# Moments of x taken by ScalarE, PE work spread over steps, and a reordered start of a Mamba and mixture-of-experts kernel

## What was changed

- The moments of `x` for sequences 2 to 7 are no longer taken by VectorE at step 0 of the body before. ScalarE takes them a body sooner, as sums at step 7 and as squares at step 13; GpSimd makes mean and scale from them at steps 10 and 14. `x` is loaded two sequences ahead.
- The normalisation moves from step 1 to 0, its transpose from 2 to 1, and the convolution, before two quarters at step 3 and one each at 4 and 5, to one quarter at each of steps 2 to 5. The Silu block of ScalarE moves from step 5 to 6.
- Group sums move from steps 2, 6, 10, 14 to 1, 6, 12, 15.
- The transpose of the second norm goes through `bank[1]` at step 12 in place of `bank[0]` at step 11. The scatter moves from steps 4 and 6 to 2 and 3.
- At the start the taps come as one row, spread over partitions by two matmuls against a row of ones, in place of a load of 128 x 1024. The relu of the first softplus stays in PSUM, and the order of four operations changes.

```diff
+SUM_AT = (6, 12, 15)
...
+        tap_row, ones_row = y[0:1, :, :].rearrange("p h t -> p (h t)"), dt[1][0:1, 0, 0:P]
...
-                if not last:
-                    load_x(b + 1, 1 - p)
+                if b + 2 < NB:
+                    load_x(b + 2, p)
...
+            sp.dma_start(tap_row, pack_d[0:1, FIRST_TAP:TAPS_END]).then_inc(tap_row_loaded, 16)
             sp.dma_start(pack[:, 0:FIRST], pack_d[:, 0:FIRST]).then_inc(first_loaded, 16)
-            sp.dma_start(pack[:, FIRST:TAPS_END], pack_d[:, FIRST:TAPS_END]).then_inc(taps_loaded, 16)
+            sp.dma_start(pack[:, FIRST:FIRST_TAP], pack_d[:, FIRST:FIRST_TAP]).then_inc(taps_loaded, 16)
             sp.dma_start(pack[:, TAPS_END:], pack_d[:, TAPS_END:]).then_inc(rest_loaded, 16)
+            load_x(1, 1)
...
-                    pe.wait_ge(dt_read, 2)
+                    pe.wait_ge(dt_ready, 1)
...
-                    pe.wait_ge(dt_read, 2 * n + 1)
+                    pe.wait_ge(dt_read, 2 * n - 1)
...
-                    pe.wait_ge(bcT_ready, n + 1)
+                    pe.wait_ge(xcT_ready, 2 * n + 2)
                 else:
-                    pe.wait_ge(q_read, 2 * NB)
                     pe.wait_ge(xn2T_ready, t)
                 for j in range(TILES):
-                    last = nc.tensor.transpose(bank[0][:, j * P:(j + 1) * P], row[:, j, 0:DM], ident)
+                    last = nc.tensor.transpose(bank[1][:, j * P:(j + 1) * P], row[:, j, 0:DM], ident)
...
-            def turn_bc(n, t):
+            def turn_bc(n):
                 pe.wait_ge(bcmul_ready, n + 1)
-                if t is not None:
-                    pe.wait_ge(xn2T_ready, t + 1)
...
-                    if s % 4 == 2 and (s >= 4 or not first) and not (last and s == 14):
-                        add_group(*((b, s // 4 - 1) if s >= 4 else (b - 1, GROUPS - 1)))
+                    if s == 1 and not first:
+                        add_group(b - 1, GROUPS - 1)
+                    if s in SUM_AT and not (last and s == SUM_AT[-1]):
+                        add_group(b, SUM_AT.index(s))
...
-                    if n is not None and s == 2:
+                    if n is not None and s == (2 if first else 1):
                         turn_xn(n)
-                    if n is not None and s == 3:
-                        conv_proj(n, 0, 0)
-                        conv_proj(n, 0, 1)
-                    if n is not None and s in (4, 5):
-                        conv_proj(n, 1, s - 4)
+                    if n is not None and s in (2, 3, 4, 5):
+                        conv_proj(n, (s - 2) // 2, s % 2)
...
-                    if t is not None and s == (9 if last else 11):
-                        turn_xn2(t, n)
                     if n is not None and s == 11:
                         turn_xc(n, 1)
                     if n is not None and s == 12:
-                        turn_bc(n, t)
+                        turn_bc(n)
+                    if t is not None and s == (9 if last else 12):
+                        turn_xn2(t, n)
...
+            pe.wait_ge(tap_row_loaded, 16)
+            pe.wait_ge(ones_row_ready, 1)
+            for i in range(2):
+                nc.tensor.matmul(dv[i][0][:, :], ones_row, tap_row[:, i * L:(i + 1) * L], start=True,
+                                 stop=True).then_inc(taps_spread, 1)
...
+            def unused(h, j):
+                return square[1][:, h, j * P:(j + 1) * P]
+            def sums1(n, p):
+                act.wait_ge(x_loaded, 16 * (n + 1))
+                if n > 2:
+                    act.wait_ge(mean1_ready, n - 2)
+                for j in range(TILES):
+                    last = nc.scalar.activation(unused(0, j), x_in[p][:, j, :], ACT.Copy, accum_out=sum1[:, j:j + 1])
+                last.then_inc(sum1_ready, 1)
+            def squares1(n, p):
+                act.wait_ge(mean1_ready, n - 1)
+                if n > 2:
+                    act.wait_ge(part1_ready, n - 2)
+                for j in range(TILES):
+                    last = nc.scalar.activation(unused(1, j), x_in[p][:, j, :], ACT.Square, bias=neg_m1[:, j:j + 1],
+                                                accum_out=sq_sum1[:, j:j + 1])
+                last.then_inc(square1_ready, 1)
...
-                    if n is not None and s == 1:
+                    if n is not None and s == (1 if first else 0):
                         normalise(n, 1 - p)
                     if first and s == 2:
                         nc.scalar.preload_act_table(ACT.Silu)
                         silu_z(0, 0, 0)
                         silu_z(0, 0, 1)
                         nc.scalar.preload_act_table_set(EXP_LN)
-                    if n is not None and s == 2:
+                    if n is not None and s == (2 if first else 1):
                         copy_xnT(n)
-                    if n is not None and s == 5:
+                    if n is not None and s == 6:
                         nc.scalar.preload_act_table(ACT.Silu)
                         silu_x(n, 0)
                         silu_x(n, 1)
...
                         normalise2(t)
                     if n is not None and s == 11:
                         copy_bcT(n)
-                    if t is not None and s == (9 if last else 11):
+                    if last and s == 9:
                         copy_xn2T(t)
                     if n is not None and s == 10:
                         softplus_exp(n)
...
                         copy_xcT(n, 1 - p, 1)
                     if n is not None and s == 12:
                         copy_bc(n)
+                        if t is not None:
+                            copy_xn2T(t)
+                    if b + 2 < NB and s == 7:
+                        sums1(b + 2, p)
+                    if b + 2 < NB and s == 13:
+                        squares1(b + 2, p)
...
-                nc.vector.tensor_scalar(relu_p[:, h, :], bank[h][:, :], dt_b[:, h:h + 1], 0.0, ALU.add,
-                                        ALU.max).then_inc(dt_read, 1)
+                nc.vector.tensor_scalar(bank[h][:, :], bank[h][:, :], dt_b[:, h:h + 1], 0.0, ALU.add,
+                                        ALU.max).then_inc(relu_first, 1)
             def dt_of_first(h):
                 dve.wait_ge(log_ready if h else log_first, 1)
-                dve.wait_ge(dt_read, h + 1)
-                nc.vector.tensor_tensor(dt[0][:, h, :], soft[:, h, :], relu_p[:, h, :],
+                dve.wait_ge(relu_first, h + 1)
+                nc.vector.tensor_tensor(dt[0][:, h, :], bank[h][:, :], soft[:, h, :],
                                         ALU.add).then_inc(dt_ready if h else dt_first, 1)
...
-                    if n is not None and s == 0:
-                        statistics(n, q)
+                    if first and s == 0:
+                        statistics(1, 1)
...
-            nc.vector.tensor_tensor(w_taps[:, :, :], w_taps[:, :, :],
-                                    w_in[:, 0:DI].unsqueeze(1).to_broadcast([P, TAPS, DI]),
-                                    ALU.mult).then_inc(w_taps_ready, 1)
+            for i in range(2):
+                dve.wait_ge(taps_spread, i + 1)
+                nc.vector.tensor_tensor(w_taps[:, 2 * i:2 * i + 2, :],
+                                        dv[i][0][:, :].rearrange("p (k d) -> p k d", k=2),
+                                        w_in[:, 0:DI].unsqueeze(1).to_broadcast([P, 2, DI]),
+                                        ALU.mult).then_inc(w_taps_ready, 1)
...
             relu_of_first(0)
+            turned_first(1)
             dt_of_first(0)
-            turned_first(1)
             relu_of_first(1)
...
+            def mean_1(n):
+                pool.wait_ge(sum1_ready, n - 1)
+                pool.wait_ge(xn_ready, n)
+                nc.gpsimd.tensor_tensor(neg_m1[:, :], sum1[:, :], const("minus_per_col"), ALU.mult).then_inc(mean1_ready, 1)
             def rstd(n):
-                pool.wait_ge(mv1_ready, n + 1)
-                nc.gpsimd.tensor_tensor(var1[:, :], mv1[:, :, 1], const("eps"), ALU.add).then_inc(var1_ready, 1)
-                if not early(n):
-                    pool.wait_ge(xn_ready, n)
-                nc.gpsimd.tensor_tensor(neg_m1[:, :], mv1[:, :, 0], const("minus_one"), ALU.mult)
+                if n < 2:
+                    pool.wait_ge(mv1_ready, n + 1)
+                    nc.gpsimd.tensor_tensor(var1[:, :], mv1[:, :, 1], const("eps"), ALU.add).then_inc(var1_ready, 1)
+                    if n:
+                        pool.wait_ge(xn_ready, n)
+                    nc.gpsimd.tensor_tensor(neg_m1[:, :], mv1[:, :, 0], const("minus_one"), ALU.mult)
+                else:
+                    pool.wait_ge(square1_ready, n - 1)
+                    nc.gpsimd.tensor_tensor(var1[:, :], sq_sum1[:, :], const("per_col"), ALU.mult).then_inc(part1_ready, 1)
+                    pool.wait_ge(part1_ready, n - 1)
+                    nc.gpsimd.tensor_tensor(var1[:, :], var1[:, :], const("eps"), ALU.add).then_inc(var1_ready, 1)
...
```

(46 more changed lines are left out.)

## The program it belongs to

```python
x = x + mamba(layernorm(x))            # x: (8, 512, 128) f32
x = x + moe(layernorm(x))
# mamba: xz = x @ in_proj.T + b; x_in, z = split(xz)              256 + 256 channels
#   xc = silu(causal_conv(x_in, 4 taps) + conv_b)
#   dt_low, B, C = split(xc @ x_proj.T)                           64 + 16 + 16
#   dt = softplus(dt_low @ dt_w.T + dt_b); A_bar = exp(dt * A)    16 states
#   h = A_bar * h + (A_bar - 1) / A * B * xc                      over 512 steps
#   y = (sum over states of h * C + D * xc) * silu(z); return y @ out_w.T + out_b
# moe: e = argmax(x @ Wr + br); gate = softmax at e
#   out = (gelu(x @ W1[e] + b1[e]) @ W2[e] + b2[e]) * gate
```

## Baseline

| what | before |
|---|---|
| time, median of 3 runs | 664.1 us |
| profiled execution, its own time | 660.92 us |
| its span | 659.1 us |
| granted TensorE clock, mean | 0.978 |
| TensorE busy | 581.7 us (88%) |
| VectorE busy | 578.3 us (88%) |
| ScalarE busy | 364.4 us (55%) |
| GpSimd busy | 486.8 us (74%) |

### Profiler output for the unedited kernel

The page is one execution under the profiler, slowest core; times in us unless marked ns, Lnnn a source line. Parts: engine busy times, 40 slices in busy tenths (PEclk is TensorE's granted clock), DMA queues, the critical chain, the costliest instruction groups (busy, mean ns, idle before and its releaser), DMA issues.

```text
span 659.1 us, 11098 instructions
## 1 busy us (share of the span) xinstructions
PE 581.7 (88%) x3659; PEld 449.2 (68%) x3659; DVE 578.3 (88%) x970; ACT 364.4 (55%) x743; POOL 486.8 (74%) x322
## 2 busy tenths in 40 slices
PE   8679998989898989898989898989897687898993
PEld 6456665767676757676767576667766564788993
DVE  4596899999999999999999999999999798677772
ACT  3483864396449643964495548554853240655662
POOL 1266689778888788888888888889888873365663
PEclk9898999999899999999999999999998898999998
DMA  5510322032104110421042005200520333244320
GB/s 176 215 59 1 123 87 81 1 147 96 48 33 160 59 73 33 159 89 44 33 185 81 25 34 197 88 7 34 193 81 9 117 131 136 78 148 120 94 75 8
DMA packets 24744, 58.63 MB, mean 89 GB/s; under 512 B 3070, under 2 KB 17410, under 8 KB 20592
## 3 DMA queue, kind: packets, MB, share of 16 engines
q1 hardware_dynamic: 21232, 50.28, 21.7%
q0 software_dynamic: 3024, 7.26, 3.1%
q10 hardware_dynamic: 432, 0.40, 0.2%
HBM read 49.35 MB, written 9.03 MB: 89 GB/s over the span
## 4 chain that ended last, share of the span: by engine, by line
PE 41%; DVE 26%; issue 14%; ACT 11%; POOL 3%; DMA 2%; DVEq 2%; SPq 1%; POOLq 0%; ACTq 0%
PE dv L539 17%; DVE dv L1018 12%; PE bank L409 9%; DVE prod L1037 5%; PE ysum L550 4%; ACT a_bar L848 3%; PE bank L423 2%; PE bank L434 2%; PE bank L441 2%; ACT row L730 1%; PE bank L449 1%; DMA pack<-pack_d 1%; PE ysum L683 1%; ACT soft L800 1%; POOL out L1500 1%
## 5 line engine op out<-in xcount | busy, mean ns | idle before, releaser
L1018 DVE TENSOR_TENSOR_SCAN dv<-dv,a_bar 128x512 f32<-128x512 f32 x256 | 311.9, 1219 | 20.2 <-PE dv L539 17.6
L539 PEld LDWEIGHTS dv<-big,xcT 128*128 128x128 f32 x2048 | 250.8, 196 | 82.0 <-DVE prod L1037 47.9
L539 PE MATMUL dv<-big,xcT 128*128 128x129 f32 (+1 forms) x2048 | 270.7, 284 | 40.4 <-DVE prod L1037 36.3
L848 ACT ACTIVATE a_bar<-dt,neg_a 128x512 f32<-128x512 f32 x256 | 169.2, 714 | 53.9 <-DVE dv L1018 50.4
L1037 DVE SCALAR_TENSOR_TENSOR prod<-dv,inv_a,big 128x512 f32<-128x512 f32 x256 | 185.1, 723 | 0.0
L1384 POOL TENSOR_TENSOR big<-pack,bc_T 128x2064 f32<-128x2064 f32 x31 | 114.0, 3677 | 0.0
L1411 POOL TENSOR_TENSOR prod<-prod 128x1024 f32<-128x1024 f32 x31 | 73.2, 2360 | 26.1 <-DVE prod L1037 25.4
L1404 POOL TENSOR_TENSOR prod<-prod 128x1024 f32<-128x1024 f32 x31 | 73.4, 2367 | 23.8 <-DVE prod L1037 23.5
L1398 POOL TENSOR_TENSOR prod<-prod 128x1024 f32<-128x1024 f32 x31 | 73.2, 2360 | 7.8 <-DVE prod L1037 7.5
L409 PE MATMUL bank<-xn_pad,pack 128*128 128x512 f32 x128 | 60.7, 609 | 3.6 <-ACT xn_pad L738 2.0
L550 PE MATMUL ysum<-prod,pack 128*128 128x512 f32 x124 | 58.3, 593 | 0.0
(11 more groups left out here) (212 smaller groups left out, 755.3 us busy)
## 6 DMA issues: line engine op xcount, KB each, us to landing
big<-c_scratch SPq DMA_DIRECT2D x32, 1024.0 KB, 4.8
big<-experts_d SPq DMA_DIRECT2D x8, 578.0 KB, 5.0
x_in<-x_d SPq DMA_DIRECT2D x8, 256.0 KB, 5.0
x_res<-x_d SPq DMA_DIRECT2D x8, 256.0 KB, 5.2
xcT<-rows_d SPq DMA_DIRECT2D x12, 129.0 KB, 2.1
skip<-rows_d SPq DMA_DIRECT2D x12, 129.0 KB, 2.2
gate_z<-rows_d SPq DMA_DIRECT2D x12, 129.0 KB, 2.1
rows_d<-pad POOLq DMA_DIRECT2D x1, 903.0 KB
```

The costliest lines, as they stand in the source:

```text
L539: last = nc.tensor.matmul(to[:, j * P:j * P + w], xcT[p][:, j, h * P:(h + 1) * P], delta[:, s, j, 0:w], start=(j == 0), stop=(j == TILES - 1),
L848: nc.scalar.activation(a_bar[(2 * s + h) % RING][:, :], dt[p][:, h, :], ACT.Exp, scale=neg_a[:, at:at + 1]).then_inc(abar_ready, 1)
L1018: nc.vector.tensor_tensor_scan(to, to, a_bar[(2 * s + h) % RING][:, :], 0.0, ALU.add, ALU.mult).then_inc(scanned, 1)
```

## A guess before measuring

The prediction took VectorE to set the pace within the bodies. Moments 7.5 us, spread 3 us and the start's 2 and 1.5 us summed to 14 us off, so 650 us, range 642 to 658.

## On the chip

The edit saved 4.3% of the run time.

| what | before | after |
|---|---|---|
| time, median | 664.22 us (662.67 to 668.03) | 636.46 us (635.89 to 636.85) |
| profiled span | 659.1 us | 634.1 us |
| granted TensorE clock, mean | 0.978 | 0.980 |
| first scan starts | 30.7 us | 30.3 us |
| first gate `y` starts | 111.8 us | 111.1 us |

The ratio is 0.9573, 95% interval 0.9532 to 0.9614: 28 us faster, where 14 had been predicted. The gates `y` (an operation of VectorE, one per sequence) cut the span into stretches. Of the 25.0 us by which the profiled span shrank, 24.2 lie between the first and the last gate, 0.7 before and 0.1 behind. The start, from which 3.5 us had been expected, gave 0.4 up to the first scan.

The account below looks back on a forecast made before the run.

Parts of the forecast that it names:

- The start: Ahead of the first scan: the pack's smaller load and a cheaper first softplus sum, 3.5 us expected together.
- VectorE sets the pace: Within the bodies: an operation taken off VectorE shortens the body nearly by its own length, if TensorE and ScalarE keep up.
- The moments of x: First term: about 1.3 us per sequence, six of the seven leave VectorE, about 7.5 us saved.
- ScalarE's eight operations: Eight more operations of 128 columns per sequence on ScalarE: some 3 us, fitting into its 45% of idle time.
- The spread of TensorE's work: Second term, steps 3 and 11: VectorE's waits for TensorE, 1.5 us per body, shrink; 3 us over all bodies.
- The load of the pack: At the start: half a megabyte goes from the pack, whose wait held 7.54 us of the chain; about 2 us saved.
- The softplus sum: At the start: the first softplus's sum, 3.13 us in the chain, takes 1.5 us less with one operand in PSUM.
- The feared way to the other side: ScalarE's sums at step 7 delay the step projection's release, 2.5 us lost per body: 667 us; slower had chance 0.06.

## Review

### Why the prediction was wrong

The change was forecast as faster, at 650 us within 642 to 658; it took 636.5 us. The side was right and the size was half of what came. The main cause of the gain is that VectorE, which sets the pace of the bodies, is held up less. Between the first and the last gate `y` (VectorE's product with `gate_z`, once per sequence) the profiled execution became shorter by 24.2 of its 452.2 us. By the intervals between VectorE's scans, 11.2 of these are scans that TensorE no longer makes late, 6.8 the moments that VectorE no longer takes, and 4.1 a wait for the scatter in the last body.

**That VectorE sets the pace** held. The wait of its scans for TensorE between the gates fell from 10.3 to 0.7 us, and a body takes 61.7 us, of which VectorE is busy for 61.2. TensorE is busy for 59.8 of them, so it makes up little of what it loses.

**The moments of x, forecast at 7.5 us,** came in at 6.8 between the gates and about 8 with the sequence ahead of the first gate. With them put back on VectorE the changed kernel took 643.1 us, 6.7 more, ratio 0.9613 to before; its last gate came 8.6 us later, 1.65 of which lay ahead of the first scan and so were not theirs. ScalarE's eight operations, with a read of the accumulator behind each, took 1.2 us for the sums and 1.5 for the squares of a sequence, near the 3 us that were forecast, and without them the stretch between the gates won back 1.1 us at most.

**The spread of TensorE's work, forecast at 3 us,** is the step that failed most. The wait that it rested on, 1.5 us per body, was read rightly and multiplied by too little: over six bodies, 0.78 us ahead of state 8 and about 1 us ahead of state 13 are 11.2 us. The rows were there; 4.5 us over three bodies is 9 over six, and the third body waited 1.8 us in one place. With the order alone put back (convolution, norm transpose and group sums) the changed kernel took 643.6 us and the interval ahead of state 8 was 2.56 us in each body again, in place of 1.77. In the first body the new order costs something: VectorE waits 7.1 us for TensorE there, where it waited 5.4, and with the order put back the first gate came 1.0 us sooner. With only the transpose of the second norm moved to bank 1, the kernel before was faster by 1.0% (ratio 0.9899) and the scan of state 13 was on time in every body.

**What the prediction did not have at all is the clock.** Where TensorE waits for ScalarE's copy of B and C, a fall of the granted clock adds to the price of the wait. In the changed kernel with the transpose put back to bank 0, TensorE stood idle for 3.1 us in each body; over the 4 us behind that the granted clock was 0.50 to 0.67 in all six, so at 1.2 GHz for about two thirds of them or more; the group of matmuls for the next states took 3.56 us in one such body and 1.95 at 2.4 GHz in a body of the kernel before; and the kernel took 653.6 us, 19.5 us more gate to gate in the profile. How much of it is the clock shows where the wait is the same in every body: with bank 0 and TensorE's order both put back it was 2.1 us, and the scan of state 13 came 1.1 us late in the two bodies in which the clock stayed at 1.00, and 1.6 to 2.7 us late in the four in which it fell. In the kernel before the same wait was 2.1 us, and the clock fell behind it in one body of six of the profiled execution; there the scan of state 13 was 0.9 us later than in the others. So in the 24.2 us the clock is a small part, and in the price of leaving out bank 1 a large one. "TensorE: Matmul & The Clock Gate" of the Trainium skill, Part 1, says that the clock is gated by how busy TensorE has recently been and that it has those two levels; the trace agrees.

**Two parts of the change need each other.** The new order makes TensorE come sooner to the transpose of the second norm, so the wait grows from 2.1 to 3.1 us: with the order put back too it was 2.09 us in every body. Bank 1 takes the wait away. Gate to gate, bank 0 costs 19.5 us with the new order and 8.8 with the old; and the new order saves 7.8 us with bank 1, but costs 2.9 with bank 0. ScalarE's new load was not the reason, since with bank 0 and the moments both put back the wait stayed at 3.1 us; nor was the later Silu block, since with the block at its old step the wait was 3.5 us.

**The scatter was left out of the sum.** The residual of the last body waited 4.0 us for the scatter's write before and not at all after. With the scatter put back at its old steps the changed kernel took 644.1 us, 7.7 us more gate to gate, and the waits for it came to 8.7 us. VectorE reached the residual 2.1 to 2.3 us after the last scatter was issued, and 2.9 to 3.1 us after it in the kernel before: the shorter bodies leave it less time, and the price of the old steps had grown with the rest of the change.

**The start, forecast at 3.5 us, gave 0.4.** The load of the pack, from which 2 us had been expected, is off the chain of waits, where it held 7.54 us, and that gained nothing: TensorE now has 24 warming matmuls (until 8.06 us) and the spread of the taps (until 9.97) in its place, and the convolution began at 11.34 us, later than the 10.64 of before. Its first eight records took 5.08 us in place of 3.70, at a clock of 0.69 and then 0.50 in stretches of 2 us. The softplus sum, from which 1.5 us had been expected, held: its first operation took 3.13 us before and takes 0.68 with one operand in PSUM; the second took 0.69 both times. From the end of those eight records to the first scan it is 13.9 us now and was 16.3. So 2.4 us were gained behind the convolution, and 0.7 by its later start and 1.4 by its longer first part were lost again. That the spreading matmuls caused the lower clock was not tried.

**The feared way to the other side,** ScalarE's sums at step 7 holding up the projection by 2.5 us per body, did not happen: VectorE's scans waited 0.7 us in all for TensorE between the gates, and none of their waits ended with ScalarE.

Gate to gate the parts put back one at a time cost 7.8 (order), 19.5 (bank), 7.7 (scatter) and 5.2 us (moments, of four sequences), 40 in all for a gain of 24: they overlap, and a part's worth depends on what the others have left. Each of these is read from one profiled execution.

Open is the difference between the medians, 27.8 us, and the spans, 25.0. The kernel before spreads more: in 31 executions beside the experiments it took 660.4 to 670.8 us, with mean clocks of about 0.97 at the short and 0.955 to 0.963 at the long ones, while the four executions of the changed kernel stayed within 635.9 and 636.9 us at 0.974 to 0.980. The profiled execution of the kernel before, 660.9 us at 0.978, is one of its short ones. That fits with clock falls that come in some executions, but they were not counted in those runs.

### What to carry to other kernels

Where an engine sets the pace, list every interval between its operations that is longer than the undisturbed one, for each round of the loop, and multiply by the rounds; a total of waits over part of the span is easily taken too small. Look at what the last round or another single round waits for, since a single wait can weigh as much as one of all the rounds. When TensorE runs ahead of the engine that sets the pace, its idle time gathers in one place, and what then stands there can pay with a lower clock as well; spread the work and take away the wait together.

### What the runs showed of the hardware that was not expected

- The transpose of the second norm through bank 0 let TensorE stand idle for 2.8 to 3.5 us in each of 18 bodies (six with bank 0 alone put back in the changed kernel, six with the moments too, six with the Silu block at step 5 too). Over the 4 us behind it the granted clock was 0.50 to 0.67 in all 18. Where the same wait was 2.0 to 2.1 us, the clock stayed at 1.00 in five of six bodies of the kernel before and in two of six with bank 0 and TensorE's order put back, and was 0.57 to 0.66 in the other five. With bank 1 alone put into the kernel before, it fell in five of five bodies near another idle stretch of 1.7 to 2.1 us, which the kernel before has too, where it fell in one of five.
- An addition on VectorE with both operands in SBUF took 3.13 us beside a build of GpSimd that ran until 27.47 us; the same operation on the other half took 0.69 us when GpSimd was idle. With one operand in PSUM and the same build running it took 0.68 us. The first ended 0.55 us after the build:

```profile
23.66 3.81 POOL L1374 TENSOR_TENSOR big<-pack,bc_T 128x516 f32<-128x516 f32 x2 [16.84 <-DVE bc_T L1008]
...
24.89 3.13 DVE L997 TENSOR_TENSOR dt<-soft,relu_p 128x512 f32<-128x512 f32 x1 [0.45 <-ACT soft L791]
...
29.48 0.69 DVE L997 TENSOR_TENSOR dt<-soft,relu_p 128x512 f32<-128x512 f32 x1 [0.20 <-ACT soft L791]
```

In the kernel after, the build and the sum at the same time:

```profile
25.75 3.81 POOL L1425 TENSOR_TENSOR big<-pack,bc_T 128x516 f32<-128x516 f32 x2 [18.94 <-DVE bc_T L1044]
...
27.56 0.68 DVE L1033 TENSOR_TENSOR dt<-bank,soft 128x512 f32<-128x512 f32 x1
```

"SBUF — State Buffer" of the Trainium skill, "SBUF: two separate sides", says that VectorE with two SBUF inputs and a GpSimd operation that reads SBUF hold the shared ports in turn, each for its whole instruction; the trace agrees.
